# Two f16 bias sums and the joining of bn_stats halves on Vector, statistics laid out by kind, two score maxima ahead of the roots

## The chip, the cores and the metric

The kernel runs on one core of a Trainium2 chip. It has five engines with instruction queues of their own: Tensor (PE), Vector (DVE), Scalar (ACT), GpSimd (POOL) and Sync (SP), which issues DMAs. Engines run their queues in order and wait for each other through semaphores. The metric is the time of one execution on the device, in microseconds, lower is better; a comparison is of medians of runs on the same chip.

## The reference

`x` is (16, 96, 96, 96), in layout n, c, H, W. Two layers:

```python
x = x + conv0(_ln_c(x))        # patches of 3x3 pixels: similarity of each pixel to 512 vectors,
                               # argmax over 512 x 9, an MLP on the winner, 1x1 convolution
t = t + ffn0(_ln_t(t))         # t: tokens (pixels) of 96 channels, ffn: 96 -> 384 -> 96
x = x + s / (2 + 1e-4 * box5x5(sum_c s*s)) ** 0.75      # s = _ln_c(x), the "LRN"
t = t + ffn1(_ln_t(t))
```

Each ffn rounds its operands to an 8-bit float with 2 mantissa bits and its sums to f16: `h = relu(q_acc(q_acc(x8 @ W1) + b1))`, `y = q_acc(q_acc(h8 @ W2) + b2)`. The last `+ b2` of each ffn is the bias of this change. Each normalization needs mean and variance over the 96 channels of a pixel.

## The kernel before, in words

A tile is 128 patches of 9 pixels (`P` = 128, `J` = 9, `C` = 96); an image has 8 tiles (`SLOTS`), and there are 128 tiles. All engines run the same list of steps (`steps`): one step a tile, in which each stage of a pipeline works on a different tile. `Step` gives a stage's tile: `fs` is 4 ahead of the step's number, `f1` 3, `f2` 2, `f3` 1, `back` 0, `tail` -1, `root2` -2, `columns` -10, `pre` -11, `rear` -12, `rtail` -13. The middle steps stand in a hardware loop whose body is the eight steps of an image. The order within a step is written out by hand in the `body` of each engine; no scheduler moves anything. Where short chained instructions would leave gaps, a generator (`between`) is advanced by one link between the longer instructions of another stage.

**Vector**, in a step: `mlp_input` of `f3` (`dots` L831, `mix`, `wnorm`, `inp` L840), the roots of four kinds of statistics (`pixel_roots`, `inverse_root`, L732 to L757: `roots`, then `nb`), score maxima 0 and 1 (`score_max`, L772), `leaky` (`h`, L845), maxima 2 and 3, the bn_stats of the input (`group_stats`, L765), the winner's vector (`win_vector`, L817 and L821), maximum 4, bn_stats of `x2`, ReLU and rounding of `ffn1` (`hidden`, L863 and L869), maxima 5 and 6, the residual `x1` (L853), maximum 7, bn_stats of `x1`, maximum 8, `hidden` of `ffn0` with the six links of `select` (L782 to L805) between its instructions. `hidden` has five places for links. In the third step of an image (slot 2) the LRN factors (`lrn_columns`, L891 to L924) are threaded in.

**GpSimd**, in a step: it waits for the roots (`nb`), then `ffn_output` for `ffn0` (bias L1044, then the sum `x2` L1047), the same for `ffn1` (`x4`), the last four pixels of `x3` (L1068, L1070), the gather of a table row (L1025), `prod_dot` (L1034) and `half_dot` (L1036), `keep_root2`, `tile_columns`, `moments` (L1001 to L1009), the gather of a pixel (L1016). In slot 1 `window_parts` makes the shares of the 5x5 box for the image before.

`bn_stats` gives for 96 numbers two triples (count, mean, sum of squared differences), one for each half. `moments` joins the halves for the three groups (x1, input, x2), 27 numbers a partition, into means (`mom`), sums of squares (`ss3`), variances (`var3`) and arguments of the roots (`args`).

**Tensor**, in a step: scores 0 and 1 (L422; two PSUM banks take turns, so score 2 needs maximum 0 taken), the last two units of `ffn0`'s tile (L407), the turn of the MLP input (`mlp_turn`, L439, needs `inp`), the transposes of `ffn1` (L392), the first MLP matrix (L444), the turn of the winner's vector (L428), scores 2 and 3 with two hidden units of `ffn1` (L399), the second MLP matrix (`mlp_mid`, L451, needs `h`), the third (L457), the vector's scores (L434), further hidden units, score 4, the convolution (L465), scores 5 to 8 with the units of `ffn0`, the last units of `ffn1`. **Scalar** copies PSUM to SBUF (L556), adds MLP biases (`z` L636, `vcs` L646), normalizes (L590) and applies the LRN columns (L604).

Of the kernel before, what the change touches and what calls it, by code (L numbers as in the profile page):

```python
# [20 lines left out]

# [11 lines left out]
P = 128  # L33
K = 3
# [79 lines left out]
def build(nc, x_tok, x_chan, wm_in, wi1_in, wi2_in, wl1_in, wl2_in, wconv_in, bmlp_in, ffn_in, shift_in,  # L114
# [4 lines left out]
    with ctx:  # L119
# [37 lines left out]
        half, c24, inv_c = (sb(n, [P, 3, J]) for n in ("half", "quarter_c", "inverse_c"))  # L157
# [8 lines left out]
        mom = [sb(f"mom_{i}", [P, 3, J]) for i in range(2)]  # L166
        ss3, var3, mtmp = sb("ss3", [P, 3, J]), sb("var3", [P, 3, J]), sb("mtmp", [P, 3, 3, J])
        args = sb("args", [P, 4, J])
        roots = [sb(f"roots_{i}", [P, 4, J]) for i in range(2)]
# [33 lines left out]
        mean_i, var_i, rstd_i, sq_i = (sb(n, [P, SLOTS, J]) for n in ("mean_i", "var_i", "rstd_i", "sq_i"))  # L203
        r2 = sb("r2", [P, J])

        cols_i = [sb(f"cols_i{i}", [P, SLOTS, J]) for i in range(4)]
# [33 lines left out]
        stats_ready, args_ready, root_ready = sem("stats_ready"), sem("args_ready"), sem("root_ready")  # L240
        mom_chain, root_chain = sem("moments_pool_chain"), sem("root_vector_chain")
# [13 lines left out]
        root2_chain, lrn_pool, lrn_chain = sem("root2_pool_chain"), sem("lrn_pool_chain"), sem("lrn_vector_chain")  # L255
# [10 lines left out]
        class Step:  # L266
# [3 lines left out]
            def __init__(self, n, slot, like=None):  # L270
# [16 lines left out]
                self.root2_image = n - (0 if known % SLOTS >= 2 else 1)  # L287
                self.columns_image = n - (1 if known % SLOTS >= 2 else 2)
# [389 lines left out]
        def _(dve):  # L678
# [4 lines left out]
            nc.vector.memset(half[:], 0.5)  # L683
            nc.vector.memset(c24[:], C / 4.0)
            nc.vector.memset(inv_c[:], 1.0 / C)
# [61 lines left out]
            def pixel_roots(k):  # L747

                dve.wait_ge(args_ready, k.moments + 1)
                if k.back is not None:  # L750
                    wait_past(dve, ffn0.x8_ready, k.back)
                rc.begin(k.moments)
                flat = lambda b: b[:, :, :].rearrange("p a j -> p (a j)")
                y = flat(roots[k.p])
                yield from inverse_root(rc, flat(args), y, rtmp[:, 0, :], rtmp[:, 1, :])
                rc.wait()
                nc.vector.scalar_tensor_tensor(out=nb1[:, :], in0=mom[k.p][:, 0, :], scalar=-1.0,  # L757
                                               in1=roots[k.p][:, 0, :], op0=ALU.mult,
                                               op1=ALU.mult).then_inc(root_ready, 1)
                yield  # L760
# [16 lines left out]
            def select(f1, p):  # L777
# [25 lines left out]
                nc.vector.scalar_tensor_tensor(out=junk[:, 0, :], in0=pick[p][:, :], scalar=1.0, in1=mom[p][:, 1, :],  # L803
# [76 lines left out]

            def lrn_columns(n, pre):


                flat = lambda b: b[:, :, :].rearrange("p s j -> p (s j)")
                alpha, beta, rstd, bias = (flat(b) for b in cols_i)
# [11 lines left out]
                for c in LRN_POLY[-2:0:-1]:  # L897
# [5 lines left out]
                lc.add(nc.vector.scalar_tensor_tensor(out=rg, in0=t, scalar=float(LRN_POLY[0]), in1=flat(rstd_i),  # L903
# [4 lines left out]
                       nc.vector.scalar_tensor_tensor(out=beta, in0=flat(mean_i), scalar=-1.0, in1=rg,  # L908
# [6 lines left out]
                lc.add(nc.vector.tensor_tensor(arg, t, flat(var_i), ALU.mult))  # L915
                yield
                lc.wait()
                lc.add(nc.vector.tensor_scalar(arg, arg, 1e-5, None, ALU.add))
# [5 lines left out]
                nc.vector.scalar_tensor_tensor(out=bias, in0=flat(mean_i), scalar=-1.0, in1=rstd, op0=ALU.mult,  # L924
# [8 lines left out]
            def body(k):  # L933
# [40 lines left out]
                between = select(k.f1, k.p) if k.f1 is not None else iter(())  # L974
# [8 lines left out]
        def _(pool):  # L983
# [6 lines left out]
            MOMENTS = 9  # L990
            mc = Chain(pool, mom_chain, MOMENTS)

            def moments(tile, p):
# [234 lines left out]
```

## Time and profile before

| | |
|---|---|
| median of 3 runs | 3763.23 us (3758.17 to 3764.24) |
| profiled execution | 3769.08 us, span of its instructions 3767.3 us |
| busy, of the span: Tensor / Vector / Scalar / GpSimd | 82% / 82% / 77% / 68% |
| mean granted Tensor clock | 0.933 |
| DMA | 53 GB/s, 16 engines 10% to 20% busy |

How to read it: the span runs from the first to the last instruction. The times of single instructions below come from this one execution. Busy is time in which an engine executes; the rest is waiting. The granted clock is a share of Tensor's full 2.4 GHz. PEld in rows is the weight load of Tensor, which overlaps its matmuls.

### The profile page before, as it was taken

Reading aid. Unit: us, or ns where it says so; the run is one execution under the profiler, and the core shown is the slowest. Engines: PE = TensorE matmul, PEld = TensorE weight load, DVE = VectorE, ACT = ScalarE, POOL = GpSimd, SP = SyncE. Lnnn points to the kernel's source line nnn. Section 1 sums busy time; section 2 is a strip of 40 time slices with the busy share of each in tenths; the row PEclk is TensorE's granted clock in tenths of the full one; section 3 lists DMA queues with packets and bytes.
Section 4 is the critical chain, followed back from the end, with each engine's and each line's share of the span. In section 5 each row is a group of like instructions: output and inputs, shape, how many; then the busy total and the mean of one; then the engine's idle time right before and its main releaser. Section 6 shows DMA issues by size and latency. Waiting matters only on the chain. (4 is left out here: it accounts for less than half of the span.)

```text
span 3767.3 us, 82608 instructions
## 1 busy us (share of the span) xinstructions
PE 3076.2 (82%) x17928; PEld 1693.3 (45%) x17928; DVE 3089.9 (82%) x11127; ACT 2898.8 (77%) x7558; POOL 2547.8 (68%) x3993
## 2 busy tenths in 40 slices
PE   5888888888888888888888888888888888888755
PEld 2444444444444444444444444444444444444432
DVE  6888989888888888888898888888889888888631
ACT  0444888877788778878788787887878787888877
POOL 2555777767777667677767776776777667777653
PEclk9999999999999999999999999999999999999855
DMA  2111111211111111111111111111111111111000
GB/s 82 45 44 36 53 58 54 63 51 51 52 58 55 58 50 54 59 48 63 50 54 59 49 55 57 52 59 53 55 58 54 50 59 54 55 57 50 23 29 34
DMA packets 64738, 197.82 MB, mean 53 GB/s; under 512 B 11391, under 2 KB 14632, under 8 KB 64168
## 3 DMA queue, kind: packets, MB, share of 16 engines
q1 hardware_dynamic: 53928, 172.76, 14.2%
q0 software_dynamic: 10240, 18.89, 2.0%
q8 instruction: 183, 3.00, 0.3%
q14 instruction: 387, 3.17, 0.3%
HBM read 134.60 MB, written 57.02 MB: 51 GB/s over the span
## 5 line engine op out<-in xcount | busy, mean ns | idle before, releaser
L422 PE MATMUL banks<-wcT,xc 128*128 128x512 f32 x2304 | 1254.2, 648 | 142.7 <-DVE mx L772 99.7
L556 ACT ACTIVATE ffn_hid<-banks 128x384 f16<-128x384 f32 x2304 | 1026.9, 487 | 307.2 <-PE banks L399 283.0
L772 DVE TENSOR_REDUCE mx<-banks 128x1 f32<-128x512 f32 x1152 | 771.8, 684 | 237.5 <-PE banks L422 229.3
L399 PE MATMUL banks<-ffn_xT,w1q 128*128 128x384 bf16 x2304 | 682.0, 349 | 183.1 <-ACT ffn_hid L556 137.6
L1044 POOL TENSOR_TENSOR ffn_f<-ffn_y,b2q 128x864 f16<-128x864 f16 x256 | 469.4, 1833 | 416.9 <-DVE nb L757 316.8
L422 PEld LDWEIGHTS banks<-wcT,xc 128*128 128x128 f32 x2304 | 429.0, 204 | 388.5 <-issue 192.5
L399 PEld LDWEIGHTS banks<-ffn_xT,w1q 128*128 128x128 bf16 x2304 | 229.7, 100 | 798.5 <-ACT ffn_hid L556 588.4
L863 DVE TENSOR_SCALAR ffn_hid<-ffn_hid,b1q 128x1152 f16<-128x1152 f16 x768 | 413.1, 549 | 125.7 <-ACT ffn_hid L556 125.6
L1047 POOL TENSOR_TENSOR x<-x,ffn_f 128x864 f32<-128x864 f32 (+1 forms) x256 | 470.1, 1836 | 66.3 <-POOL ffn_f L1044 66.1
L590 ACT ACTIVATE ffn_x<-x,cols 128x96 fp8e5<-128x96 f32 x1152 | 461.3, 456 | 0.0
L556 ACT ACTIVATE ffn_y<-banks 128x480 f16<-128x480 f32 (+1 forms) x512 | 257.2, 531 | 227.1 <-PE banks L407 225.7
L590 ACT ACTIVATE ffn_x<-x,nb,roots 128x96 fp8e5<-128x96 f32 x1152 | 424.8, 455 | 0.0
L1034 POOL TENSOR_TENSOR prod_dot<-xt,wrow 128x864 f32<-128x864 f32 x128 | 278.2, 2173 | 211.2 <-DMA wrow<-vector_table,vidx 211.2
L765 DVE BATCH_NORM_STATS2 st<-x 128x6 f32<-128x96 f32 (+1 forms) x2304 | 407.9, 245 | 9.8 <-POOL x L1047 9.5
L556 ACT ACTIVATE ffn_xT<-banks 96x384 bf16<-96x384 f32 x768 | 345.5, 483 | 73.0 <-PE banks L392 37.6
L465 PE MATMUL banks<-wc,h 128*128 128x480 f32 (+1 forms) x1024 | 393.5, 527 | 0.0
L407 PEld LDWEIGHTS banks<-w2q,ffn_hid 128*128 128x128 f16 x6912 | 330.2, 101 | 134.6 <-issue 80.8
L407 PE MATMUL banks<-w2q,ffn_hid 128*128 128x96 bf16 x6912 | 356.6, 212 | 38.9 <-DVE ffn_hid L869 38.8
L392 PE MATMUL banks<-ident_b,ffn_x 128*96 128x128 bf16 x2304 | 227.0, 225 | 166.1 <-ACT ffn_xT L556 139.2
L869 DVE TENSOR_SCALAR ffn_hid<-ffn_hid 128x1152 uint16<-128x1152 uint16 x768 | 338.1, 453 | 0.0
L392 PEld LDWEIGHTS banks<-ident_b,ffn_x 128*96 128x96 fp8e5 x2304 | 176.6, 125 | 279.1 <-issue 269.5
L604 ACT ACTIVATE x<-x,cols 128x96 f32 (+1 forms) x640 | 293.7, 461 | 0.5 <-POOL cols L1056 0.5
(147 smaller groups left out, 4451.7 us busy)
## 6 DMA issues: line engine op xcount, KB each, us to landing
xt<-x_tok_in SPq DMA_DIRECT2D x128, 432.0 KB, 3.2
xc<-x_chan_in SPq DMA_DIRECT2D x128, 432.0 KB, 3.6
out_tok<-x SPq DMA_DIRECT2D x128, 432.0 KB, 2.5
win<-x_tok_in,xrow POOLq DMA_INDIRECT x128, 2.6
wrow<-vector_table,vidx POOLq DMA_INDIRECT x128, 2.7
shift<-shift_in SPq DMA_DIRECT2D x1, 960.0 KB, 5.5
vector_table<-wtab SPq DMA_DIRECT2D x1, 384.0 KB, 2.9
w1raw<-w_in SPq DMA_DIRECT2D x1, 288.0 KB, 6.1
```

The costliest lines, as they stand in the source:

```text
L392: last = pe.matmul(bank[0:C, i * P:(i + 1) * P], ffn.x8[:, u * G + i, :], ident_b[:, :], start=True, stop=True)
L399: last = pe.matmul(bank[:, 0:GW], w1q[:, ffn.layer, c * P:(c + 1) * P], ffn.xT[:, g * GW:(g + 1) * GW], start=True, stop=True)
L407: last = pe.matmul(bank[:, (j - j0) * C:(j - j0 + 1) * C], ffn.hid[:, c, j * P:(j + 1) * P], w2q[:, ffn.layer, c, :], start=(c == 0), stop ...
L422: last = pe.matmul(ps_score[score_bank(j)], xc[p][:, j, :], wcT[:, :], start=True, stop=True)
L465: last = pe.matmul(bank[:, 0:(j1 - j0) * C], h1[:, q, :], wc[:, q, j0 * C:j1 * C], start=(q == 0), stop=(q == 1))
L556: return nc.scalar.activation(dst, src, ACT.Copy)
L590: last = nc.scalar.activation(ffn.x8[:, j, :], x[:, j, :], ACT.Identity, bias=bias_c[:, j:j + 1], scale=scale_c[:, j:j + 1], saturate=False)
L765: last = nc.vector.bn_stats(st3[:, which, j, :], src[:, j, :])
L772: nc.vector.tensor_reduce(mx[p][:, j:j + 1], ps_score[score_bank(j)], AX.X, ALU.max).then_inc(score_taken, 1)
L863: nc.vector.tensor_scalar(ffn.hid[:, c, :], ffn.hid[:, c, :], b1q[:, ffn.layer, c:c + 1], 0.0, ALU.add, ALU.max).then_inc(ffn.rounded, 1)
L1044: tt(ffn.f[:, :, :], ffn.y[:, :, :], b2, ALU.add).then_inc(ffn.f_ready, 1)
L1047: tt(dst, x, ffn.f[:, :, :], ALU.add).then_inc(ready, 1)
```

## The change

The bias sum of both ffns, `ffn.f = ffn.y + b2`, moves from GpSimd to Vector (`ffn_bias`), after the roots and ahead of `leaky`; GpSimd's `ffn_output` keeps the residual sum. `moments` moves from GpSimd to Vector as further links behind `select`. Its formulas lose the scaling by constant tensors: the sum of the two means (`twice`) is kept and the factor 0.5 goes into what uses it, and the variance is a scaled sum of squares (`ssq`). Roots, `twice` and `ssq` of a tile lie in one buffer by kind (`pix`), as do those of an image (`img`) and the LRN columns (`cols_i`), so that `keep_root2` and `tile_columns` are one copy each; the squares of the roots are made once an image in `window_parts`. Maxima 0 and 1 go ahead of what is left of the roots.

```diff
+        img = sb("img", [P, 3, SLOTS, J])
+        pix = [sb(f"pix_{i}", [P, 3, 4, J]) for i in range(2)]
+        twice = [b[:, 0, 0:3, :] for b in pix]
+        ssq = [b[:, 1, 0:3, :] for b in pix]
+        roots = [b[:, 2, :, :] for b in pix]
...
             def pixel_roots(k):
-                dve.wait_ge(args_ready, k.moments + 1)
+                dve.wait_ge(mom_chain, (k.moments + 1) * MOMENTS)
...
+            def moments(tile, p):
+                dve.wait_ge(stats_ready, tile + 1)
+                wait_past(dve, root_ready, tile)
+                wait_past(dve, kept, tile - 6)
+                hold(dve, passed["vector"])
+                mc.begin(tile)
+                of = lambda i: st3[:, :, :, i]
+                d, m2 = mtmp[:, 0, :, :], mtmp[:, 1, :, :]
+                mc.add(nc.vector.tensor_tensor(d, of(1), of(4), ALU.subtract),
+                       nc.vector.tensor_tensor(m2, of(2), of(5), ALU.add))
+                yield
+                mc.wait()
+                mc.add(nc.vector.tensor_tensor(d, d, d, ALU.mult))
+                yield
+                mc.add(nc.vector.tensor_tensor(twice[p], of(1), of(4), ALU.add))
+                yield
+                mc.wait()
+                mc.add(nc.vector.scalar_tensor_tensor(out=ssq[p], in0=d, scalar=C / 4.0, in1=m2, op0=ALU.mult,
+                                                      op1=ALU.add))
+                yield
+                mc.wait()
+                mc.add(nc.vector.scalar_tensor_tensor(out=args[:, 0:3, :], in0=ssq[p], scalar=1.0 / C,
+                                                      in1=eps[:, :, :], op0=ALU.mult, op1=ALU.add),
+                       nc.vector.tensor_copy(args[:, 3, :], ssq[p][:, 1, :]))
+                yield
...
+            def ffn_bias(ffn, tile, added):
+                dve.wait_ge(ffn.taken, (tile + 1) * UNITS + 2)
+                wait_past(dve, added, tile)
+                b2 = b2q[:, ffn.layer, :].rearrange("p (o c) -> p o c", o=1).broadcast_to([P, J, C])
+                nc.vector.tensor_tensor(ffn.f[:, :, :], ffn.y[:, :, :], b2, ALU.add).then_inc(ffn.f_ready, 1)
...
             def body(k):          # Vector
                 if k.f3 is not None:
                     mlp_input(k.f3, k.p, between)
+                scores(0, 2)
                 run(between)
-                scores(0, 2)
+                if k.rtail is not None:
+                    ffn_bias(ffn1, k.rtail, x4_ready)
+                if k.tail is not None:
+                    ffn_bias(ffn0, k.tail, x2_ready)
                 if k.f3 is not None:
                     leaky(k.f3)
...
-                between = select(k.f1, k.p) if k.f1 is not None else iter(())
+                between = chain(select(k.f1, k.p) if k.f1 is not None else (),
+                                moments(k.stats, k.q) if k.stats is not None else ())
...
             def ffn_output(ffn, tile, x, dst, ready):          # GpSimd
-                pool.wait_ge(ffn.taken, (tile + 1) * UNITS + 2)
-                wait_past(pool, ready, tile)
-                b2 = b2q[:, ffn.layer, :].rearrange("p (o c) -> p o c", o=1).broadcast_to([P, J, C])
-                tt(ffn.f[:, :, :], ffn.y[:, :, :], b2, ALU.add).then_inc(ffn.f_ready, 1)
                 pool.wait_ge(ffn.f_ready, tile + 2)
...
             def tile_columns(k):
-                for i in range(4):
-                    last = nc.gpsimd.tensor_copy(cols[k.p][:, i, :], at(cols_i[i], k.columns & SLOTS - 1))
-                last.then_inc(cols_ready, 1)
+                nc.gpsimd.tensor_copy(cols[k.p][:, :, :], cols_i[:, :, k.columns_slot, :]).then_inc(cols_ready, 1)
...
             def keep_root2(k):
-                r2c.add(tt(r2[:, :], r, r, ALU.mult))
-                nc.gpsimd.tensor_copy(at(mean_i, slot), mom[k.p][:, 2, :])
-                nc.gpsimd.tensor_copy(at(var_i, slot), var3[:, 2, :])
-                nc.gpsimd.tensor_copy(at(rstd_i, slot), r)
-                r2c.wait()
-                r2c.link(tt(at(sq_i, slot), ss3[:, 2, :], r2[:, :], ALU.mult))
+                nc.gpsimd.tensor_copy(img[:, :, k.root2_slot, :], pix[k.p][:, :, 2, :]).then_inc(kept, 1)
...
             def window_parts(n):
+                pool.wait_ge(kept, (n + 1) * SLOTS)
+                lp.link(tt(r2_i[:, :], rstd_i, rstd_i, ALU.mult))
+                lp.link(tt(sq_i[:, :], ssq_i, r2_i[:, :], ALU.mult))
...
             def body(k):          # GpSimd
-                if k.stats is not None:
-                    moments(k.stats, k.q)
```

GpSimd's `moments`, which goes, has ten instructions: a subtraction and two sums of the halves, a square, two products with constant tensors, a sum, a third product with a constant tensor, a copy and the sum with `eps` (L1001 to L1009).

## Rows read from the trace of the kernel before

**Rows 1.** Table of stretches: length, busy us (instructions) by engine, granted clock, DMA share, GB/s.

```profile
...
1020.48:1045.96 25.48, 22.27 (x138) 12.26 (x137) 23.18 (x84) 22.65 (x60) 19.04 (x29) 1.00 0.19 59
988.29:1020.48 32.19, 24.48 (x143) 13.54 (x144) 29.53 (x108) 23.48 (x62) 19.71 (x29) 0.89 0.15 47
400.00:3500.00 3100.00, 2615.94 (x15636) 1448.06 (x15635) 2667.24 (x9624) 2526.62 (x6596) 2218.38 (x3442) 0.96 0.17 55
...
```

**Rows 2.** Waits from 400 to 3500 us: total, times, longest.

```profile
...
POOL ffn_f L1044 <- DVE nb L757: 269.1, 108, 5.8
...
PEld banks L439 <- DVE inp L840: 71.7, 85, 2.0
...
DVE roots L732 <- DVE wnorm L836: 22.5, 92, 0.6
...
```

**Rows 3.** Timeline of Vector, eighth maximum to roots: start us, length us [idle before].

```profile
...
1036.13 0.69 DVE L772 TENSOR_REDUCE mx<-banks 128x1 f32<-128x512 f32 x1 [0.99 <-PE banks L422]
...
1043.58 0.17 DVE L733 TENSOR_SCALAR rtmp<-args 128x36 f32<-128x36 f32 x1
1043.66 0.31 DVE L840 SCALAR_TENSOR_TENSOR inp<-wrow,mix,wnorm 128x96 f32<-128x96 f32 x1
1043.89 0.19 DVE L737 TENSOR_TENSOR rtmp<-roots 128x36 f32<-128x36 f32 x1
1044.12 0.20 DVE L740 TENSOR_TENSOR rtmp<-rtmp 128x36 f32<-128x36 f32 x1
...
```

**Rows 4.** Timelines of Tensor and Scalar around L439 and L451.

```profile
...
930.75 0.32 PE L439 MATMUL banks<-ident,inp 128*105 128x128 f32 x1
...
986.87 0.32 PE L439 MATMUL banks<-ident,inp 128*105 128x128 f32 x1
...
1023.47 0.82 PE L451 MATMUL banks<-h,wi 96*96 96x128 f32 x6
...
1044.03 0.36 PE L439 MATMUL banks<-ident,inp 128*105 128x128 f32 x1 [0.65 <-DVE inp L840]
...
1046.80 1.13 PE L422 MATMUL banks<-wcT,xc 128*128 128x512 f32 x2 [0.34 <-DVE mx L772]
...
1020.98 0.86 ACT L636 ACTIVATE z<-banks,bmlp 96x128 f32<-96x128 f32 x3
...
```

**Rows 5.** Groups of Vector by shape, 400 to 3500 us: busy us, mean ns.

```profile
...
L869 DVE TENSOR_SCALAR ffn_hid<-ffn_hid 128x1152 uint16<-128x1152 uint16 x669 | 292.6, 449 | 0.0
...
L853 DVE TENSOR_TENSOR x<-xt,banks 128x480 f32<-128x480 f32 x112 | 72.2, 645 | 0.0
...
L853 DVE TENSOR_TENSOR x<-xt,banks 128x384 f32<-128x384 f32 x112 | 61.4, 548 | 0.0
...
```

**Rows 6.** Timeline of Vector around `inp`, the first maxima and `h` in four steps.

```profile
...
929.38 0.32 DVE L840 SCALAR_TENSOR_TENSOR inp<-wrow,mix,wnorm 128x96 f32<-128x96 f32 x1
...
931.79 1.29 DVE L772 TENSOR_REDUCE mx<-banks 128x1 f32<-128x512 f32 x2
934.56 1.92 DVE L845 SCALAR_TENSOR_TENSOR h<-z 96x384 f32<-96x384 f32 x1 [1.49 <-ACT z L636]
...
985.99 0.32 DVE L840 SCALAR_TENSOR_TENSOR inp<-wrow,mix,wnorm 128x96 f32<-128x96 f32 x1
...
990.61 0.55 DVE L845 SCALAR_TENSOR_TENSOR h<-z 96x384 f32<-96x384 f32 x1 [0.93 <-ACT z L636]
...
1021.87 1.25 DVE L845 SCALAR_TENSOR_TENSOR h<-z 96x384 f32<-96x384 f32 x1
...
```

**Rows 7.** Timeline of GpSimd, the bias beside `h`.

```profile
...
1020.88 1.82 POOL L1044 TENSOR_TENSOR ffn_f<-ffn_y,b2q 128x864 f16<-128x864 f16 x1 [1.38 <-DVE nb L757]
...
```

**Rows 8.** Timeline of Vector in the step with the LRN factors.

```profile
...
996.68 0.77 DVE L895 TENSOR_SCALAR lbuf<-lbuf 128x72 f32<-128x72 f32 x1
997.49 0.91 DVE L899 SCALAR_TENSOR_TENSOR lbuf<-lbuf 128x72 f32<-128x72 f32 x1
...
1001.57 2.00 DVE L732 TENSOR_SCALAR cols_i<-lbuf 128x72 int32<-128x72 int32 x1
...
```

More of the change, by code:

```diff
@@ L20 @@
 from contextlib import ExitStack
+from itertools import chain
 import numpy as np
@@ L156, in build @@
         pow_half = sb("pow_half", [P, V // P])
-        half, c24, inv_c = (sb(n, [P, 3, J]) for n in ("half", "quarter_c", "inverse_c"))
         eps = sb("eps", [P, 3, J])
@@ L752, in pixel_roots @@
                 rc.begin(k.moments)
[L753 removed]
+                flat = lambda b: b.rearrange("p a j -> p (a j)")
                 y = flat(roots[k.p])
[L755 removed]
+                yield from inverse_root(rc, flat(args[:, :, :]), y, rtmp[:, 0, :], rtmp[:, 1, :])
                 rc.wait()
[L757 removed]
+                nc.vector.scalar_tensor_tensor(out=nb1[:, :], in0=twice[k.p][:, 0, :], scalar=-0.5,
                                                in1=roots[k.p][:, 0, :], op0=ALU.mult,
                                                op1=ALU.mult).then_inc(root_ready, 1)
+                yield
+            MOMENTS = 7
+            mc = Chain(dve, mom_chain, MOMENTS)
+            def moments(tile, p):
[22 more added lines that the diff above has]
+                       nc.vector.tensor_copy(args[:, 3, :], ssq[p][:, 1, :]))
+                assert mc.done == mc.per
                 yield
@@ L802, in select @@
                 f1c.wait()
-                nc.vector.scalar_tensor_tensor(out=junk[:, 0, :], in0=pick[p][:, :], scalar=1.0, in1=mom[p][:, 1, :],
+                nc.vector.scalar_tensor_tensor(out=junk[:, 0, :], in0=pick[p][:, :], scalar=0.5, in1=twice[p][:, 1, :],
                                                op0=ALU.mult, op1=ALU.mult, accum_out=wmean[p][:, 0:1])
@@ L902, in lrn_columns @@
                 lc.wait()
-                lc.add(nc.vector.scalar_tensor_tensor(out=rg, in0=t, scalar=float(LRN_POLY[0]), in1=flat(rstd_i),
+                lc.add(nc.vector.scalar_tensor_tensor(out=rg, in0=t, scalar=float(LRN_POLY[0]), in1=rstd_i,
                                                       op0=ALU.add, op1=ALU.mult))
@@ L914, in lrn_columns @@
                 lc.wait()
-                lc.add(nc.vector.tensor_tensor(arg, t, flat(var_i), ALU.mult))
+                lc.add(nc.vector.tensor_tensor(arg, t, ssq_i, ALU.mult))
                 yield
                 lc.wait()
-                lc.add(nc.vector.tensor_scalar(arg, arg, 1e-5, None, ALU.add))
+                lc.add(nc.vector.tensor_scalar(arg, arg, 1.0 / C, 1e-5, ALU.mult, ALU.add))
                 yield
@@ L923, in lrn_columns @@
                 assert lc.done == lc.per
-                nc.vector.scalar_tensor_tensor(out=bias, in0=flat(mean_i), scalar=-1.0, in1=rstd, op0=ALU.mult,
+                nc.vector.scalar_tensor_tensor(out=bias, in0=twice_i, scalar=-0.5, in1=rstd, op0=ALU.mult,
                                                op1=ALU.mult).then_inc(lrn_ready, 1)
```

53 lines of the change are left out of this document (13 added, 40 removed).

## The prediction, made before the change was built or run

> **What bounds the kernel now.** I read the page's busy shares first (the table above has them). No engine is full: Tensor and Vector stand at 82%, Scalar at 77%, GpSimd at 68%. So the kernel is held by hand-overs between three nearly full engines, and what an edit is worth depends on its place in a step. The table of stretches cuts steps out of the loop, from one `nb` on Vector to the next [rows 1]. An undisturbed ordinary step is 25.48 us with Vector busy 23.18 us of it, Tensor 22.27, Scalar 22.65 and GpSimd 19.04. The step with the LRN factors takes 32.19 us and Vector is busy 29.53 us. From 400 to 3500 us Vector is busy 2667 us of 3100 and GpSimd 2218, all from the same table; 112 tiles pass there, 27.7 us each.
>
> Then the waits of that stretch [rows 2]. Tensor waits for `inp` from Vector in 85 of 112 tiles; that is the turn of the MLP input, L439, which stands in Tensor's queue ahead of everything else that the step does for `ffn1`. GpSimd's longest wait is for `nb` (269 us): it stands idle until Vector lets it go. The reader is to see that GpSimd waits for Vector and that Tensor does too.
>
> The timelines show the loop that closes on itself. On Vector [rows 3] nothing is idle from the eighth score maximum at 1036.13 (it had waited 0.99 us for Tensor) on to the next step, but for waits of 0.2 us and less: statistics, ninth maximum, the ReLU and rounding of `ffn0`, `select`, `mlp_input`, roots. `inp` ends at 1043.97 and Tensor, idle for 0.65 us, starts L439 at 1044.03 [rows 4]. From L439 the Tensor queue runs to L451, which needs `h` from Vector; L451 feeds `vcs` on Scalar; then Tensor, Scalar (its nine norms) and Tensor again lead to the eighth maximum. Vector time between that maximum and `inp` is therefore time of the step.
>
> **The moments.** GpSimd's ten small instructions and the scaling by constants go; Vector gets seven. `select` has six yields and `hidden` five places, so `select` fills them all and all seven instructions stand behind the last rounding, ahead of `dots`: the one place that gates `inp`. None of it is hidden. Vector instructions that wait for the one before start 0.23 us apart (1043.89, 1044.12), those that don't 0.08 us (1043.58, 1043.66) [rows 3]. Subtract, add, (wait) square, sum, (wait) ssq, (wait) args, copy make 0.08 + 0.23 + 0.08 + 0.23 + 0.23 + 0.08 + 0.08 = 1.0 us. Three waits and a count stand ahead of them, and the statistics are read with a stride of six; I take 1.2. The ends are 1.0 and, with all seven chained, 1.6. What leaves GpSimd returns little: Vector's wait ahead of the roots (22.5 us in 92 tiles) came from its own `wnorm` [rows 2], which stays, and the pixel gather, issued earlier, is on none of the long waits.
>
> **The two biases.** GpSimd loses two of 1.82 us a tile; Vector gets two between `nb` and the leaky ReLU `h`. No Vector row has a sum of two f16 tensors. Its f32 sums give 0.645 us for 480 elements and 0.548 for 384 [rows 5]: 1.01 ns an element and 0.16 us fixed, so 1.03 us for 864, the upper end. The f16 rounding with one input tensor takes 0.449 us for 1152 [rows 5]: 0.25 ns an element, so 0.38 us, the lower end. A sum reads two tensors where the rounding reads one; I take half the rounding's rate, 0.5 ns, so 0.60 us. Successive Vector instructions start about 0.09 us before the last ends (two maxima of 0.69 take 1.29 [rows 3, 6]), so the pair costs 2 x 0.51 and 0.1 for its waits: 1.1 us, ends 0.7 and 2.0. The Trainium skill (VectorE: DVE Perf Modes, "The perf-mode tier table") gives a `tensor_tensor` on 16-bit SBUF data twice the f32 rate; no run here shows it, and by it the sum would be the same.
>
> **What the biases give back.** `h` takes 0.553 us when it starts ahead of GpSimd's work (990.61), and 1.25 us when it starts 1.0 us after GpSimd's bias has begun (1021.87 against 1020.88) [rows 6, 7]; it then ends 0.4 us after that bias, as if it had begun only there. In the new order GpSimd can't start before the second bias ends, and `h` is right behind that bias on Vector: 0.70 us back. The Trainium skill (SBUF — State Buffer, "Who interferes with whom") says that Vector instructions with two SBUF inputs and GpSimd instructions that read SBUF exclude each other for a whole instruction; by that rule, the trace agrees.
>
> **The earlier maxima.** Moving maxima 0 and 1 ahead of the roots costs Vector nothing (same work). It frees the third score's bank 2 us sooner: Tensor's wait of 0.34 us (1046.80 in [rows 4]) goes.
>
> **Laying out by kind.** Four column copies and five instructions of `keep_root2` become one each, two of image size join `window_parts`; about 1.1 us of GpSimd time a tile. It stands before nothing that Vector or Tensor waits for, so nothing; if that cover were gone it would be a gain of at most that.
>
> **The sum for an ordinary step.** Take the time from `inp` to L451. By Vector: + 1.1 - 0.70 = + 0.4 us; `h` had ended at 1023.12 and L451 started at 1023.47 [rows 4, 6], so 0.35 is slack and L451 is 0.05 late. By Tensor: - 0.34. The later one counts: + 0.05. With the moments: + 1.25 us. Four of eight steps are like this.
>
> The others, from [rows 4, 6]. Loop end: `inp` ends at 929.70 but Tensor starts L439 only at 930.75, so 1.05 of the moments is hidden: + 0.2. Step behind it: `h` waited 1.49 us for `z` and was held for 1.92; now Vector comes to it at 933.08 + 1.2 + 1.1 = 935.4, ends at 935.95 instead of 936.48, so - 0.65 beside the carried 0.15, and the moments at its end bring it to + 0.55. Window sums: 0.56 us of slack before L439 (986.31 to 986.87), + 0.7. LRN: Vector is full; `h` ends at 992.5 for 991.2, of which 0.64 was counted, less 0.35 of slack as above, + 0.3. Three Vector instructions of a kind that else takes 0.2 us are 0.77, 0.91 and 2.00 us long there [rows 8], beside GpSimd's `x3` products and `prod_dot`: 3.1 us lost. GpSimd comes to the `x3` products two instructions of 1.82 us after it starts, not four, so the first two losses (1.3) may go. I count half, - 0.65, and the moments: + 0.85. An image: 4 x 1.25 + 0.2 + 0.55 + 0.7 + 0.85 = 7.3 us, sixteen images 117 us.
>
> Ends of the run: the last bias is 1.2 us shorter on Vector. Clock: the mean granted clock is 0.96 in the loop, 0.89 in the step of 32.19 us and 1.00 in that of 25.48 [rows 1]. With Tensor idler some half-speed time may go; I take - 10 us. Against the profiled execution's 3769.1 us (span 3767.3): + 117 - 11 = 3875. The median of the runs is 5.9 us below the profiled execution, so 3869 us.
>
> **Rivals.** (a) The f16 sum runs at the f32 rate: + 0.86 us in six steps of eight and half of it in one, 5.6 us an image, + 90: 3960. Against: the other f16 instructions are far faster than that. (b) GpSimd's add gets ahead of `h`, which is then held for 1.92 instead of 0.55 us: + 1.37 in seven steps, + 150: about 4020. It decides if `h` isn't ready when the second bias ends; `z` ends at 1021.84 [rows 4] plus 1.2 and the biases at about 1024, so 1 us of margin. The skill's exclusion rule, same section, would make this of any late `h`. (c) Faster: the gain of a lighter GpSimd decides. If Vector's 1.2 + 1.1 us were taken up by the waits that it has (2.3 us idle in the 25.48 us step [rows 1]), what remains is Tensor's 0.34 in seven steps and the 3.1 us of LRN losses: - 5.5 us an image, - 88 us: about 3675. It decides from the point where L439 doesn't wait for `inp`; against it stand the 0.65 us that it waits, in 85 of 112 tiles, and that Vector's large waits lie behind the place of the additions, for work that shifts with them. (d) No change: half-speed time and LRN losses give back all 117. The clock can give little: undisturbed steps are the rule already.
>
> **Chances.** My case 0.58, (a) 0.20, (b) 0.07, (c) 0.10, (d) 0.05. About 0.2% (8 us) is what a measurement of this kernel can tell. My case with 1.0 to 1.6 us moments, 0.7 to 2.0 us biases and the LRN losses going or staying runs from 3815 to 3950; with (a) up to 3985. Range 3805 to 3985, faster 0.10, same 0.05, slower 0.85.
>
> **What would show it.** Seven moments instructions between the last rounding and `dots` within 1.0 to 1.6 us; the f16 sums at 0.60 us; `h` at 0.55; Tensor's wait at L439 near 1.8 us and in more tiles; no wait for the maximum at the third score; ordinary steps near 26.7 us; GpSimd at some 45% busy and waiting for the biases. I am wrong if `inp` comes no later after the eighth maximum, or if Tensor's wait at L439 stays.

## The result, and the profile after

The changed kernel takes 3867.3 us (median of 8 runs, 3864.9 to 3870.7), the kernel before 3763.0 (8 runs, 3758.2 to 3768.0): ratio 1.0278, interval 1.0267 to 1.0289. It is slower by 104 us. The profiled execution took 3868.2 us (span 3866.4).

The table of stretches of the changed kernel, with the columns of [rows 1]: the loop from 400 to 3500 us, a piece right behind the MLP turn, an ordinary step with such half-speed time in it, and the one ordinary step that had least.

```profile
core 0: us, PE busy (x) PEld busy (x) DVE busy (x) ACT busy (x) POOL busy (x), PEclk, DMA share, GB/s
400.00:3500.00 3100.00, 2604.28 (x15157) 1477.35 (x15155) 2704.09 (x10319) 2471.65 (x6417) 1281.56 (x1296) 0.93 0.17 53
1111.80:1115.20 3.40, 3.17 (x12) 2.33 (x13) 3.07 (x14) 2.35 (x8) 0.00 (x0) 0.54 0.02 5
1113.77:1141.28 27.51, 23.51 (x138) 13.24 (x137) 24.12 (x93) 22.78 (x59) 11.32 (x10) 0.93 0.18 55
1517.10:1543.70 26.60, 22.03 (x136) 12.64 (x135) 23.93 (x92) 22.18 (x58) 11.26 (x10) 0.97 0.18 57
```

GpSimd has lost 937 us of work in the loop (2218 to 1282) and nobody is faster for it. Vector is about as full as before. The granted clock of the loop fell from 0.96 to 0.93, where I had expected it to rise: ordinary steps now have a piece at the lower level (0.54 over the piece shown, so nearly all of it at 1.2 GHz).

Waits of the same stretch, answering to [rows 2]:

```profile
engine line waited for: us in total, times, longest us
POOL x L1069 <- DVE ffn_f L922: 815.0, 109, 11.0
POOL win L1042 <- DVE xrow L831: 575.9, 108, 5.9
...
DVE mx L808 <- PE banks L429: 168.8, 201, 1.7
...
PEld banks L446 <- DVE inp L876: 154.0, 96, 2.1
PE banks L446 <- DVE inp L876: 141.8, 97, 1.9
```

GpSimd waits for Vector's biases, as forecast. Tensor's wait for `inp` at the MLP turn (L439 before, L446 now) has more than doubled: the weight loads waited 71.7 us before and 154.0 now.

Why it is late stands in Vector's timeline, from the last instructions of `select` to `h`, answering to [rows 3, 6]:

```profile
start us, us, engine line op out<-in xcount [idle before <-releaser]
1107.64 0.08 DVE L841 DVE_READ_ACCUMULATOR junk<-pick,pix 128x1 f32 x1
1107.67 0.21 DVE L779 TENSOR_TENSOR mtmp<-st 128x27 f32<-128x27 f32 x1
1107.79 0.20 DVE L780 TENSOR_TENSOR mtmp<-st 128x27 f32<-128x27 f32 x1
1108.03 0.19 DVE L783 TENSOR_TENSOR mtmp<-mtmp 128x27 f32<-128x27 f32 x1
...
1108.69 0.17 DVE L794 COPY args<-pix 128x9 f32<-128x9 f32 x1
1108.77 0.60 DVE L867 TENSOR_REDUCE dots<-half_dot 128x9 f32<-128x432 f32 x1
...
1110.37 0.31 DVE L876 SCALAR_TENSOR_TENSOR inp<-wrow,mix,wnorm 128x96 f32<-128x96 f32 x1
1110.60 1.28 DVE L808 TENSOR_REDUCE mx<-banks 128x1 f32<-128x512 f32 x2
...
1113.86 0.17 DVE L761 SCALAR_TENSOR_TENSOR nb<-pix 128x9 f32<-128x9 f32 x1
1114.05 1.13 DVE L922 TENSOR_TENSOR ffn_f<-ffn_y,b2q 128x864 f16<-128x864 f16 x2
1115.10 0.55 DVE L881 SCALAR_TENSOR_TENSOR h<-z 96x384 f32<-96x384 f32 x1
```

The moments take 1.10 us, 1107.67 to 1108.77. The two f16 sums take 1.13 us together, and `h` right behind them 0.55. Tensor, at the same place:

```profile
start us, us, engine line op out<-in xcount [idle before <-releaser]
1108.80 0.29 PE L414 MATMUL banks<-w2q,ffn_hid 128*128 128x96 bf16 x3
1110.74 0.36 PE L446 MATMUL banks<-ident,inp 128*105 128x128 f32 x1 [1.65 <-DVE inp L876]
```

The clock of the stretches table falls to its lower level 1.3 us behind this row.

For what follows, the loop was cut into steps from `nb` to `nb` (88 steps from the 25th on). A half-speed stretch is a time in which the granted clock is at its lower level. A step counts as "with" when more than 1.7 us of it are at half speed, else as "without". An image has four ordinary steps and four others: the loop end (where the hardware loop goes round), the step behind it, the one in which GpSimd makes the window sums, and the one with the LRN factors. Ordinary steps, 44 in each kernel, in us; the last column counts all half-speed stretches of the loop from 400 to 3500 us:

| kernel | steps without, mean | steps with, mean | all, mean | stretches in the loop |
|---|---|---|---|---|
| before | 25 of 25.68 | 19 of 27.24 | 26.35 | 60 |
| after | 1 of 26.61 | 43 of 27.51 | 27.49 | 105 |
| e4, biases only | 44 of 25.74 | 0 | 25.74 | 30 |
| e9, change without moments | 44 of 25.72 | 0 | 25.72 | 29 |
| e7, moments behind `inp` | 33 of 27.03 | 11 of 28.71 | 27.45 | 53 |
| e8, a third bias | 30 of 27.36 | 14 of 27.92 | 27.54 | 50 |
| e10, after, a third of the wait filled | 23 of 26.89 | 21 of 27.52 | 27.19 | 73 |
| e11, before, Tensor's wait filled | 36 of 25.64 | 8 of 27.27 | 25.94 | 42 |
| e12, after, Tensor's wait filled | 38 of 26.62 | 6 of 27.52 | 26.74 | 34 |

The one step "without" of the changed kernel still has some 1.6 us at half speed (its clock is 0.97). What such a step takes with none at all is told better by e12, where 33 ordinary steps have none and take 26.62 us on average, and by e10, where 7 do and take 26.62; the other 16 "without" of e10 have 1.3 to 1.7 us of it.

Where the stretches begin matters for what follows. In the changed kernel 80 of the 105 begin 0.1 to 2.1 us (median 1.3) after Tensor has gone on at L446, each after a wait of over 1.4 us. The other 25 lie in the loop end and the LRN step. In the kernel before 34 of the 60 begin 2.1 to 3.2 us after Tensor has gone on at L439, and the other 26 lie in the same two kinds of step. In e4, e9 and e12 there are 28, 28 and 24 that don't follow the turn of `inp` within 5 us, nearly all of them in these two kinds of step.

The other four steps of an image, mean before and after: loop end 29.56 and 30.99, the step behind it 27.91 and 27.08, window sums 28.06 and 28.98, LRN 32.23 and 31.66. With the ordinary ones (four of + 1.14) an image is 5.5 us longer.

### The profile page after: what moved, and what is told of

It is laid out like the page before. It is cut to its first block and busy times, and to the rows that moved or that the text cites. A ratio compares the mean times of both kernels' runs of the same rounds, so it can differ in the third digit from the quotient of the medians.

```text
span 3866.4 us, 80817 instructions
## 1 busy us (share of the span) xinstructions
PE 3155.0 (82%) x17928; PEld 1778.4 (46%) x17928; DVE 3223.9 (83%) x12311; ACT 2912.8 (75%) x7558; POOL 1510.1 (39%) x1543
## 5 line engine op out<-in xcount | busy, mean ns | idle before, releaser
L429 PE MATMUL banks<-wcT,xc 128*128 128x512 f32 x2304 | 1275.2, 658 | 89.6 <-DVE mx L808 49.6
L429 PEld LDWEIGHTS banks<-wcT,xc 128*128 128x128 f32 x2304 | 445.0, 213 | 319.3 <-issue 200.3
L899 DVE TENSOR_SCALAR ffn_hid<-ffn_hid,b1q 128x1152 f16<-128x1152 f16 x768 | 392.8, 524 | 104.1 <-ACT ffn_hid L563 104.1
L597 ACT ACTIVATE ffn_x<-x,nb,pix 128x96 fp8e5<-128x96 f32 x1152 | 425.2, 457 | 0.0
L1042 POOL DMA_INDIRECT win<-x_tok_in,xrow x128 | 129.6, 1012 | 695.1 <-DVE xrow L831 665.2
L414 PEld LDWEIGHTS banks<-w2q,ffn_hid 128*128 128x128 f16 x6912 | 340.8, 103 | 130.4 <-issue 77.3
L414 PE MATMUL banks<-w2q,ffn_hid 128*128 128x96 bf16 x6912 | 366.6, 215 | 35.3 <-DVE ffn_hid L905 35.1
L1060 POOL TENSOR_TENSOR prod_dot<-xt,wrow 128x864 f32<-128x864 f32 x128 | 311.4, 2432 | 207.5 <-DMA wrow<-vector_table,vidx 207.5
L399 PE MATMUL banks<-ident_b,ffn_x 128*96 128x128 bf16 x2304 | 237.3, 231 | 154.9 <-ACT ffn_xT L563 128.7
```

Of the source, the lines that this page charges most:

```text
L399: last = pe.matmul(bank[0:C, i * P:(i + 1) * P], ffn.x8[:, u * G + i, :], ident_b[:, :], start=True, stop=True)
L414: last = pe.matmul(bank[:, (j - j0) * C:(j - j0 + 1) * C], ffn.hid[:, c, j * P:(j + 1) * P], w2q[:, ffn.layer, c, :], start=(c == 0), stop ...
L429: last = pe.matmul(ps_score[score_bank(j)], xc[p][:, j, :], wcT[:, :], start=True, stop=True)
L597: last = nc.scalar.activation(ffn.x8[:, j, :], x[:, j, :], ACT.Identity, bias=bias_c[:, j:j + 1], scale=scale_c[:, j:j + 1], saturate=False)
L899: nc.vector.tensor_scalar(ffn.hid[:, c, :], ffn.hid[:, c, :], b1q[:, ffn.layer, c:c + 1], 0.0, ALU.add, ALU.max).then_inc(ffn.rounded, 1)
```

## The experiments

Kernels e1 to e4 ran beside 11 runs of the kernel before (median 3772.1 us), e5 to e8 beside 11 others (3770.9), e9 and e10 beside 9 (3762.9), e11 and e12 beside 18 (3764.8). Ratios are against these. The diffs are cut to their core.

**e1, the early maxima alone** (kernel before).

```
+                scores(0, 2)
                 run(between)
-                scores(0, 2)
```

> The kernel before with one edit: maxima 0 and 1 ahead of the roots. My theory has two gains from it: Tensor's wait of 0.34 us for maximum 0 at the third score goes, and `h` (L845) now stands right behind `nb` on Vector, so that it begins ahead of GpSimd's bias and takes 0.55 us instead of 1.25. L451 comes 0.34 us earlier in six or seven steps of eight: 3763 - 38 = about 3725 us. The rival, that Tensor's time up to L451 is covered anyway and the order of the maxima is worth nothing, expects 3763.

Measured: 3823.3 us, 1.0133 (1.0106 to 1.0161). Slower, a miss for every theory. `h` takes 955 ns on average, not the 0.55 us expected (1220 before). Its waits and groups:

```profile
POOL ffn_f L1044 <- DVE nb L757: 394.1, 110, 7.1
```

```profile
L1044 POOL TENSOR_TENSOR ffn_f<-ffn_y,b2q 128x864 f16<-128x864 f16 x256 | 482.4, 1885 | 536.1 <-DVE nb L757 461.4 <-issue 65.8 <-ACT ffn_y L556 9.0
L863 DVE TENSOR_SCALAR ffn_hid<-ffn_hid,b1q 128x1152 f16<-128x1152 f16 x768 | 478.6, 634 | 137.3 <-ACT ffn_hid L556 137.3
```

GpSimd waits for `nb` at the top of its step, 394.1 us in place of 269.1 [rows 2], as `nb` now comes two maxima later; all of its queue is later. The bias and ReLU at L863 take 634 ns a piece in place of 549. What a late GpSimd meets, and that this makes the 51 us, was read from these rows and not tried by itself.

**e2, the changed kernel with the maxima back behind the roots** (the same two lines the other way).

> The changed kernel with maxima 0 and 1 back behind the roots (biases and moments stay on Vector). My theory: Vector's path to `h` is what binds L451 in the changed kernel, and it has the same work in either order; Tensor's 0.34 us wait for maximum 0 comes back but fits in. So 3867 to 3880 us. The rival, that the early maxima gave something here too, expects 0.34 us more a step, 3905.

Measured: 3900.7 us, 1.0344 (1.0308 to 1.0380). In the changed kernel the early maxima are worth 0.6%, some 25 us, nearer to the rival. But they are not worth it where the rival looked: ordinary steps are the same (27.39 us for 27.49), as the theory had it, and the loss is in the step behind the loop end (27.83 for 27.08) and in the LRN step (32.54 for 31.66).

**e3, the moments alone** (changed kernel, early maxima and layout kept, the two bias sums back on GpSimd).

```
-                if k.rtail is not None:
-                    ffn_bias(ffn1, k.rtail, x4_ready)
-                if k.tail is not None:
-                    ffn_bias(ffn0, k.tail, x2_ready)
```

> The changed kernel with both biases back on GpSimd (moments on Vector, layout by kind and early maxima stay). My theory: 1.2 us more to `inp` in ordinary steps, less Tensor's 0.34 us; `h` at 0.55 us because it stands right behind `nb`. + 0.86 us in five to six steps of eight: about 3763 + 70 = 3835 us. The rival, that it is the biases that cost, expects about 3745.

Measured: 3912.5 us, 1.0379 (1.0339 to 1.0419), slower than the whole change, another miss. GpSimd waits 668 us for `nb`, then runs its biases beside `h`, whose mean is 1056 ns where the expectation had 0.55 us.

**e4, the biases and early maxima alone** (kernel before, moments on GpSimd).

```
+                scores(0, 2)
                 run(between)
-                scores(0, 2)
+                if k.rtail is not None:
+                    ffn_bias(ffn1, k.rtail, x4_ready)
+                if k.tail is not None:
+                    ffn_bias(ffn0, k.tail, x2_ready)
```

> The kernel before with both biases on Vector and the early maxima; moments stay on GpSimd. My theory: the biases cost 1.1 us, `h` gives back 0.70 and 0.35 is slack, so ordinary steps stay within 0.1 us; the step behind the loop's end and the LRN step gain 0.65 us each: about 3745 us. The rival, that the biases cost what they last, expects + 1.1 us a step, 3900.

Measured: 3709.0 us, 0.9844 (0.9810 to 0.9879): faster than both kernels, and by more than expected.

**e5, e4 with one bias moved ahead of the eighth maximum.**

```
-                if k.rtail is not None:
-                    ffn_bias(ffn1, k.rtail, x4_ready)
...
+                if k.rtail is not None:
+                    ffn_bias(ffn1, k.rtail, x4_ready)
                 scores(7, 8)
```

GpSimd's sum that uses this bias (`x4`) also moves, behind `tile_columns`; that part of the edit isn't shown, and it wasn't tried by itself.

> This is the kernel of e4 (moments on GpSimd, both biases on Vector, early maxima), in which the bias of ffn1 moves from ahead of h to ahead of the eighth maximum (just before score maximum 7, where Vector waits for Tensor), and GpSimd's x4 sum that uses it moves behind tile_columns. Theory: with the biases on Vector the chain from the eighth maximum runs through roots, biases and h, since Tensor waits 0.57 us for h at the second turn of the MLP in e4; one bias of 0.51 us leaves that chain, Tensor's wait for h goes, and some 0.5 us a step come back in seven steps of eight: about 3.5 us an image, 55 us, 3650 to 3660 us. Rival: inp and Tensor's own queue set the step, and the wait for h only took the place of another: 3700 to 3710, as e4. Second rival: the bias lands where Vector has no idle time, and the eighth maximum is late by 0.5 us instead: 3710 to 3740.

Measured: 3815.8 us, 1.0119 (1.0085 to 1.0152). A miss by more than the second rival's own range. Ordinary steps with little half-speed time are 25.69 us for 25.74 in e4, which hides two directions. Of the four ordinary steps of an image two are shorter (25.38 us for 25.67 and 25.39 for 25.65) and two, where they have no half-speed time, longer (25.85 for 25.67 and 26.05 to 26.20 for 25.94). So 0.3 us of the 0.5 came back in half of them, and nothing on balance. And 15 of 44 ordinary steps now have half-speed stretches, the loop end is 33.0 us for 30.9 and the LRN step 34.3 for 31.7. Whether the late bias or the late `x4` sum makes these losses stays open.

**e6, e4 with the maxima back behind the roots.**

> The kernel of e4 with maxima 0 and 1 back behind the roots: the two biases on Vector alone, moments on GpSimd. Theory: with GpSimd no longer full, a nb that is 1.3 us later costs it nothing, and the early maxima give Tensor's 0.34 us at the third score, as the prediction had it; without them the time is 0.2 to 0.3 us a tile above e4, 3735 to 3750 us. Rival: the early maxima cost here what they cost in e1 (51 us) through a late nb, and without them it is faster than e4, 3660 to 3690. If both cancel, 3700 to 3715.

Measured: 3714.1 us, 0.9859 (0.9826 to 0.9892), the same as e4 within the intervals. With moments and GpSimd as before, the two f16 sums alone make the kernel 1.4% faster. That is what the expectation had for the case that gain and cost of the early maxima cancel. The early maxima thus cost 1.3% with the biases on GpSimd (e1), nothing with them on Vector (e4 against e6), and give 0.6% in the changed kernel (e2).

**e7, the changed kernel with the moments behind `inp`.**

```
-                between = pixel_roots(k) if k.moments is not None else iter(())
+                between = chain(moments(k.moments, k.p) if k.moments is not None else (),
+                                pixel_roots(k) if k.moments is not None else ())
...
-                between = chain(select(k.f1, k.p) if k.f1 is not None else (),
-                                moments(k.stats, k.q) if k.stats is not None else ())
+                between = select(k.f1, k.p) if k.f1 is not None else iter(())
```

> The changed kernel, with six of the seven moments instructions moved from ahead of dots to behind inp (ahead of maxima 0 and 1 and of the roots). inp comes some 1.0 us earlier after the eighth maximum; nb, biases and h come as late as in the changed kernel. Theory A (the place ahead of inp is the cost, as the prediction put it): Tensor's wait at L446 falls from 1.65 us to about 0.6, ordinary steps from 27.5 us to 26.4, and the time to 3750 to 3780 us. Theory B (any Vector work between the eighth maximum and h is on the loop, wherever it stands): the wait only moves to the second MLP turn, for h, of 1.6 us or so, and the time stays at 3830 to 3870 us; what it then gains is what the granted clock gives back, if the falls follow the wait at L446.

Measured: 3870.9 us, 1.0283 (1.0248 to 1.0317), unchanged: theory B. The trace shows five of the seven instructions behind the first two maxima and two ahead of `inp`, in Vector's wait for `wnorm`. Tensor's timeline shows the wait at its new place, and the table of stretches an undisturbed step:

```profile
start us, us, engine line op out<-in xcount [idle before <-releaser]
1160.81 0.36 PE L446 MATMUL banks<-ident,inp 128*105 128x128 f32 x1 [0.73 <-DVE inp L876]
...
1167.16 1.07 PE L458 MATMUL banks<-h,wi 96*96 96x128 f32 x6 [1.86 <-DVE h L881]
```

```profile
400.00:3500.00 3100.00, 2523.15 (x15146) 1397.21 (x15146) 2706.56 (x10321) 2460.63 (x6416) 1284.44 (x1296) 0.96 0.16 53
1138.20:1165.24 27.04, 22.17 (x137) 12.12 (x136) 24.05 (x93) 22.76 (x61) 11.34 (x10) 1.00 0.18 55
```

The wait for `inp` is 0.7 us again, as before the change, and Tensor now waits 1.86 us for `h`. The clock is back at 0.96, but undisturbed ordinary steps are 27.03 us for 26.61, and the two cancel (27.45 and 27.49 over all 44). So the moments cost their time anywhere between the eighth maximum and `h`, not ahead of `inp` alone.

**e8, the changed kernel with a third bias sum** (between the other two).

```
+                if ffn is ffn0:
+                    nc.vector.tensor_tensor(spare[:, :, :], ffn.y[:, :, :], b2, ALU.add)
```

> The changed kernel with a third f16 bias sum on Vector behind the two, into a tile that nobody reads: 0.51 us more ahead of h, and nothing ahead of inp. It gives the slope of the chain through h. Theory: h had slack in the changed kernel because Tensor comes 1.65 us late to L446, so less than the 0.51 us a step arrives: 0.1 to 0.3 us a step, 15 to 40 us, 3880 to 3905 us. Rival (the chain through h sets the step): the whole 0.51 us in seven steps of eight and more, 55 to 65 us, 3920 to 3935. Second rival: GpSimd waits longer, its adds come ahead of h or of the LRN factors, 3940 and more.

Measured: 3878.8 us, 1.0302 (1.0268 to 1.0336): at most some 12 us more than the change, with intervals that overlap, for 0.51 us a tile, 65 us in all. The small price isn't slack: Tensor now waits for `h` as well (89.2 us in 80 tiles), undisturbed steps are 27.36 us for 26.61. But the stretches fell from 105 to 50, and over all 44 the ordinary steps are 27.54 us for 27.49: the clock paid for it.

**e9, the changed kernel with the moments back on GpSimd** (everything else of the change stays).

```
-                between = chain(select(k.f1, k.p) if k.f1 is not None else (),
-                                moments(k.stats, k.q) if k.stats is not None else ())
+                between = select(k.f1, k.p) if k.f1 is not None else iter(())
...
+                if k.stats is not None:
+                    moments(k.stats, k.q)
                 if k.f1 is not None:
                     gather_pixel(k.f1, k.p)
```

> The changed kernel with the moments back on GpSimd (eight instructions there, in the layout by kind, so that column copies and the keeping of the image's row stay one instruction each); biases on Vector and early maxima stay. It is the whole change without its moments, and differs from e4 by the layout alone. Theory (the moments on Vector are the whole loss, the layout is nothing, as the prediction had it): 3700 to 3715 us, as e4, so that the moments cost the changed kernel some 158 us. Rival: GpSimd's 1.1 us less work a tile brings the pixel gather forward, which the step at the loop end waits for by 5 us in e4 (2.8 in the kernel before): up to 1.4 us an image and 22 us, 3680 to 3690 us. Second rival: the moments were not the loss by themselves, but with the layout: 3740 us or more.

Measured: 3695.1 us, 0.9821 (0.9798 to 0.9844), the fastest kernel of the study. Its stretches:

```profile
400.00:3500.00 3100.00, 2611.45 (x15942) 1454.66 (x15942) 2727.22 (x10000) 2580.55 (x6735) 1706.88 (x2395) 0.97 0.18 55
1057.80:1083.40 25.60, 22.02 (x137) 12.10 (x136) 23.03 (x86) 22.64 (x60) 14.67 (x19) 1.00 0.18 60
```

The moments alone cost the changed kernel 1.0278 / 0.9821 = 1.047, some 170 us. The time is 5 us below the range of the theory and 5 us above that of its first rival. The layout by kind is worth 0.2% against e4, with intervals that overlap, so it isn't shown to be worth anything; the loop end, where the rival looked for a gain, is 30.3 us for 30.9.

**e10, the changed kernel with Tensor's wait filled.**

```
+                wait_past(pe, x1_ready, f3)
+                for _ in range(4):
+                    pe.transpose(ps_a[:, 0:P], ident[:, :], ident[:, :])
                 pe.wait_ge(inp_ready, f3 + 1)
-                wait_past(pe, x1_ready, f3)
```

> The changed kernel, with four transposes of the identity on Tensor ahead of its wait for inp at L446 (into the part of the bank that the turn of inp then overwrites; Tensor waits 1.65 us there in the changed kernel). It leaves every other engine's work as it is. Ordinary steps of the changed kernel have one half-speed stretch of the granted clock in 43 of 44, each beginning 1.5 us after Tensor goes on from L446, and take 27.5 us, and the one without it 26.6. Theory (Tensor's idle wait brings the half speed, and the half speed is in the time): the stretches go, the granted clock of the loop rises from 0.93 to 0.96 and more, ordinary steps fall to 26.6 to 26.8 us, 3770 to 3800 us. Rival (as in e7 and e8, where the clock rose to 0.96 and 0.97 at the same time of 3871 to 3879): the clock rises and the time stays within 3850 to 3870, Vector's chain binds. Second rival: the stretches stay, and the time with them, or the transposes are in the way of inp: 3865 to 3900.

Measured: 3840.5 us, 1.0214 (1.0184 to 1.0245), 27 us less for more work, between the ranges of the theory and its first rival. Stretches 105 to 73. Four transposes turned out to occupy Tensor for less than I had reckoned, since they overlap: six take 0.84 us (below), so four some 0.56, a third of the wait.

**e11, the kernel before with two such transposes ahead of L439.**

> The kernel before, with two transposes of the identity on Tensor ahead of its wait for inp at L439 (0.28 us each in e10; the wait is 0.65 us in ordinary steps). Question: where the 67 us of e9 come from, when the prediction's sum of its parts without the moments is about nothing. Undisturbed ordinary steps are 25.68 us before and 25.72 in e9, but 19 of 44 of before have a half-speed stretch and take 27.24, and none of e9 has one; 44 of the 60 stretches of before begin 3 us after a wait at L439. Theory (the gain of the biases in ordinary steps is the half-speed stretch that no longer comes, and Tensor's idle time at L439 brings it): the stretches after L439 become fewer, ordinary steps fall from 26.35 us to 25.7 to 26.0, and the time to 3720 to 3745 us. Rival: the stretches come as before, and the gain of the biases has to do with GpSimd and Vector: 3755 to 3775 us. Second rival: the transposes hold the turn of inp up where it is early: 3775 to 3790 us.

Measured: 3740.0 us, 0.9937 (0.9915 to 0.9958), as the theory had it. 11 of 19 disturbed ordinary steps are gone; at 1.56 us each over 44 steps that is 0.39 us a step, 25 us over 64 ordinary steps, which is the 25 us measured.

**e12, e10 with six transposes.**

> The kernel of e10 with six transposes in place of four (1.7 us, the whole of Tensor's wait of 1.65 us at L446). In e10 ordinary steps without a half-speed stretch (23 of 44) took 26.89 us and those with one 27.52. Theory: with the wait filled all of these stretches go, ordinary steps are 26.9 us, four times 0.3 us an image less and as much again in the other steps: 3800 to 3825 us. Rival: the transposes now come in the way of inp, and what the clock gives goes: 3835 to 3870 us.

Measured: 3784.5 us, 1.0057 (1.0042 to 1.0073), beyond the best that the theory offered.

```profile
400.00:3500.00 3100.00, 2624.25 (x16194) 1485.69 (x16194) 2752.73 (x10570) 2514.52 (x6554) 1312.06 (x1335) 0.98 0.17 54
1093.24:1119.86 26.62, 22.71 (x144) 12.72 (x143) 23.93 (x93) 22.62 (x60) 11.26 (x10) 1.00 0.18 57
```

```profile
1114.95 0.84 PE L446 MATMUL banks<-ident 128*128 128x128 f32 x6
...
1116.73 0.36 PE L448 MATMUL banks<-ident,inp 128*105 128x128 f32 x1 [0.94 <-DVE inp L878]
```

Only Tensor's queue is changed: Vector's busy time in the step (23.93) and the step itself (26.62) are those of the least disturbed step of the changed kernel (23.93 and 26.60 in the table of stretches). Tensor still waits for `inp`, 0.94 us behind the transposes. 83 of the 104 us lost are back. Of the 80 stretches that began behind the turn of `inp`, 10 are left; of the other 25, 24.

## Why the prediction was right, and where it wasn't

The time, 3867 for 3869, and the sign were right, and so was the main cause, the moments on Vector between the eighth maximum and `inp`. But the sum was right as a whole and wrong in two large terms that cancelled. That it came within 2 us is luck.

**Right.** The moments at 1.2 us (1.10 to 1.2 measured). The f16 sum at 0.60 us: the mean of 256 is 0.605. By the Trainium skill (VectorE: DVE Perf Modes, "The perf-mode tier table") such a sum runs at twice the f32 rate, and the trace agrees: the prediction's f32 line gives 1.03 us. `h` at 0.55, in 107 of 109 tiles ahead of GpSimd's sum (mean 0.576). The Trainium skill (SBUF — State Buffer, "Who interferes with whom") makes that the case where neither holds the other, and the 1056 ns of e3 the other; both agree. Tensor's wait at L446 of 1.65 us in ordinary steps for "near 1.8". No wait for the maximum at the third score outside the LRN step. GpSimd at 41% of the loop, waiting for the biases. Rival (a), the f32 rate, and rival (b), GpSimd ahead of `h`, are out by these rows. Rival (c) is out as a forecast, though the change without its moments comes near its time (e9: 3695 us for 3675), in good part by another mechanism (below).

**The clock term failed.** "With Tensor idler some half-speed time may go; I take - 10 us." It went the other way: 60 stretches of the loop became 105, the granted clock 0.96 became 0.93, and 83 us came back when six transposes kept Tensor at work for 0.84 us of the wait (e12). A stretch costs an ordinary step of the changed kernel 0.9 us (27.51 less the 26.62 of e12's steps without any), one of the kernel before 1.56. The prediction had the row for it, a clock of 0.89 in one stretch and 1.00 in another [rows 1], and read it as a property of steps; of the 60 stretches of the kernel before, 34 begin 2 to 3 us behind Tensor's wait at L439, the very wait that it forecast to grow. (The expectation of e11 says 44: it takes in ten that begin much later.) The Trainium skill (TensorE: Matmul & The Clock Gate, "A second HAM failure mode: psum-queue depth-cycling") says that brief idle times between groups of matmuls can make the clock swing between its levels; the trace agrees, with 80 stretches right behind waits of 1.65 us, 10 of them left when the wait is partly filled. Had I weighed it, it would have been a term of the right sign.

**The structure was sized too large.** Compare the two kernels with Tensor's wait filled, e11 and e12, where most of the clock's part is gone: 3784.5 less 3740.0 is 44 us. By steps, from the profiled executions, it is + 0.80 in each of four ordinary ones, + 1.07 at the loop end, - 0.92 behind it, + 0.19 with window sums and - 0.48 with LRN: 3.1 us an image, 49 us. The prediction had 7.3 us an image, 117. Term by term, before against after where nothing else is said:
- An ordinary step, 1.25 us: without half-speed time 25.68 to 26.62, 0.94. The biases and all else give + 0.04 of it (e9, 25.72), for the 0.05 of the sum. The moments give 0.9, for 1.2: they take 1.10 us of Vector, and some of it is hidden.
- Loop end, + 0.2: + 1.43 in the changed kernel. The 1.05 us of cover was not there. There Vector waits ahead of `dots` for a gathered tile, 2.8 us on average before and in e9, and with the moments just ahead of that wait it became longer, not shorter: 3.3 us in the changed kernel. So the wait shifts with Vector's work and hides none of it. e9 has + 0.78 at the loop end without any moments on Vector. What sets the wait was not tried.
- The step behind it, + 0.55: - 0.83. The direction of the bias part was right (`h` no longer waits for `z` nor is held, 0.55 for 1.92 us) and its size, - 0.65, too small: e9 has - 1.57.
- LRN, + 0.85: - 0.57. The losses at the two short Vector instructions went wholly (0.190 and 0.221 us for 0.77 and 0.91 [rows 8]), not by half, and the one of 2.00 us fell to 1.06 on average. A new one took part of their place: an instruction further on in the LRN factors (L960 in the changed kernel; the one in its place before, L918, takes 0.18 us) takes 1.9 to 2.0 us in 9 of 16 images, beside GpSimd's `prod_dot`, and 1.17 on average. That makes a net gain of some 0.8 us an image, and leaves open why the moments cost nothing there.
- Window sums, + 0.7: + 0.92.

So + 44 of structure for 116, + 60 of clock for - 10. That the biases and the rest would give nothing was wrong in the same way: e9 is 68 us faster than the kernel before, and 43 of it (19 stretches of 1.56 us over 44 steps, times 64) is half-speed time that no longer comes. Why it doesn't come in e9, where Tensor waits for `inp` some 0.6 us as before and another 0.57 us for `h`, stays open.

**What e7 adds.** I put the cost to the place ahead of `inp`. It is wider: with most of the moments behind `inp` Tensor's wait moves to `h`, 1.86 us, at the same time of the kernel. And e8 shows the reverse: 0.51 us more of Vector time a tile cost at most some 12 us instead of 65, while the clock rose. Three kernels whose ordinary steps "without" are 26.61, 27.03 and 27.36 us (after, e7, e8) came out within 12 us of each other, where 0.75 us over 64 steps would be 48. That is the hazard of reading an experiment's time without its clock.

## What to carry to other kernels

Work moved off a busy engine is worth what the path gains where it lands: here a GpSimd freed of 937 us didn't make the kernel faster, and 1.1 us of small instructions on Vector between the last score maximum and the MLP's input cost 170 us, some of it by the clock, while two sums of 0.6 us in the same region, right ahead of an instruction that they had been colliding with on GpSimd, gained 1.4%. Test parts of a bundle alone, and also together: the early maxima were worth - 1.3%, 0 and + 0.6% depending on where the biases stood. And where an edit lengthens a wait of Tensor that comes back in each step, price the clock in with it: count the half-speed stretches and see what wait stands before them; a few transposes that nobody reads, put in that wait, show within one run how much of the loss is the clock.

## What was not expected of the hardware

- A recurring wait of Tensor of 1.65 us in a step of 27 us was followed by a half-speed stretch 1.3 us (median) after it ended, in 80 cases, and 70 of these went when transposes worth 0.84 us stood in the wait (e12, granted clock 0.93 to 0.98).
- Length of a wait alone doesn't tell: e7 has 99 waits of over 0.6 us (165 us in all, 1.86 in the one shown) at L458 and only 28 stretches that begin within 2 us behind one, and e9 waits of some 0.6 us at two places in most tiles and no stretch in any ordinary step.
- Successive transposes of the identity take 0.28 us each by their rows and 0.14 us of Tensor's time (six in 0.84).
- GpSimd's `prod_dot` takes 2.43 us on average in the changed kernel and 2.17 before, the same instruction on the same data. It goes with the biases and not with the moments: 2.42 to 2.47 us in e4, e6 and e9, with the biases on Vector and no moments there, and 2.10 in e3, with the moments on Vector and no biases. That GpSimd is held up by Vector, and not only the other way, is one reading of it; what holds it wasn't tried.
